# Two chained norms of an embedding stage become one, with a combined root factor

### What does this kernel compute?

```python
h = _L0_tok_ref(x, L0_tok_W)                  # einsum + positions, (8, 1024, 128)
h = jnp.concatenate([h, txt], axis=1)         # (8, 1536, 128)
h = h + _L0_attn_ref(_layernorm(h), ...)      # _layernorm: (x - m) / sqrt(v + 1e-5)
...
# inside _L0_attn_ref:
mu = jnp.mean(inputs, axis=-1, keepdims=True)
var = jnp.var(inputs, axis=-1, keepdims=True)
x = (inputs - mu) * jax.lax.rsqrt(var + EPS) * gamma + beta
q, k, v = x @ Wq.T + bq, x @ Wk.T + bk, x @ Wv.T + bv
```

### What does the change do?

The mean of a normed row is zero and its variance is v/(v+eps), so both norms together divide h - m by sqrt(v*(1+eps) + eps*eps). The second pass over the rows and the buffer `z` are gone, the root is taken once per turn, and the places of the three `parts` of VectorE, of the root on ScalarE and of the signal `s_hread` are other ones.

```diff
@@ -211,7 +211,6 @@
         bvb = sb("bvb", [P, D])
         xt = sb("xt", [F_IN, 2, CH])
         h = sb("h", [P, NT, D])
-        z = sb("z", [P, NT, D])
         z2 = [sb(f"z2_{p}", [P, NT, D]) for p in range(2)]
         st = sb("st", [P, NT, 6])
         mv = sb("mv", [P, NT, 2])
@@ -231,7 +230,7 @@
                 "z_done", "zt_ready", "xn_ready", "qk_ready", "full_ready", "lo_done", "v_ready", "v_done",
                 "var_ready", "std_ready", "chain", "v_store_begun"))
         s_out = [sem(f"em_out_stored{p}") for p in range(2)]
-        links = 2 * (2 * NT + 3)
+        links = 2 * NT + 3
 
 
         def all_turns(eng, turn):
@@ -349,23 +348,20 @@
                 act.sem_inc(s_full, 1)
 
                 def turn(b, p, nth, ahead, here):
-                    def root(n):
-                        act.wait_ge(s_var, 2 * b + n + 3)
+                    def root():
+                        act.wait_ge(s_var, b + 2)
                         act.activation(std[:, :], var[:, :], ACT.Sqrt).then_inc(s_std, 1)
 
                     if ahead and not here:
-                        root(0)
-                        root(1)
+                        root()
                     if here:
                         for k in range(NC):
-                            if ahead and k == NC - 1:
-                                root(1)
                             cols = slice(k * CH, (k + 1) * CH)
                             act.wait_ge(s_zt, NC * b + k + 1)
                             act.activation(xn[:, cols], b_z[:, :], ACT.Identity, bias=g.beta[:, 0:1],
                                            scale=g.gamma[:, 0:1]).then_inc(s_xn, 1)
-                            if ahead and k == 0:
-                                root(0)
+                            if ahead and k == 1:
+                                root()
                             act.wait_ge(s_qk, NC * b + k + 1)
                             act.wait_ge(s_lo, NC * b + k + 1)
                             if k == 0:
@@ -413,26 +409,28 @@
                     dve.wait_ge(s_hpart, 2 * b + 4)
                     dve.sem_inc(s_h0, 1)
 
-                    for n, (src, dst) in enumerate(((h, z), (z, z2[1 - p]))):
-                        for t in range(NT):
-                            ch.add(dve.bn_stats(st[:, t, :], src[:, t, :]))
-                        ch.settle_apart()
-                        for t in range(NT):
-                            ins = dve.bn_aggr(mv[:, t, :], st[:, t, :])
-                            if t == NT - 1:
-                                ch.add(ins)
-                        ch.settle()
-                        dve.tensor_scalar(var[:, :], mv[:, :, 1], EPS, None, ALU.add).then_inc(s_var, 1)
-                        dve.wait_ge(s_std, 2 * b + n + 3)
-                        ch.add(dve.reciprocal(rstd[:, :], std[:, :]))
-                        ch.settle()
-                        for t in range(NT):
-                            ch.add(dve.tensor_scalar(dst[:, t, :], src[:, t, :], mv[:, t, 0:1], rstd[:, t:t + 1],
-                                                     ALU.subtract, ALU.mult))
-                        ch.settle()
-                        dve.sem_inc(s_z if n else s_hread, 1)
-                        if here:
-                            parts(n)
+                    if here:
+                        parts(0)
+                    for t in range(NT):
+                        ch.add(dve.bn_stats(st[:, t, :], h[:, t, :]))
+                    ch.settle_apart()
+                    for t in range(NT):
+                        ins = dve.bn_aggr(mv[:, t, :], st[:, t, :])
+                        if t == NT - 1:
+                            ch.add(ins)
+                    ch.settle()
+                    dve.tensor_scalar(var[:, :], mv[:, :, 1], 1.0 + EPS, EPS * EPS, ALU.mult, ALU.add).then_inc(s_var, 1)
+                    if here:
+                        parts(1)
+                    dve.wait_ge(s_std, b + 2)
+                    ch.add(dve.reciprocal(rstd[:, :], std[:, :]))
+                    ch.settle()
+                    for t in range(NT):
+                        ch.add(dve.tensor_scalar(z2[1 - p][:, t, :], h[:, t, :], mv[:, t, 0:1], rstd[:, t:t + 1],
+                                                 ALU.subtract, ALU.mult))
+                    ch.settle()
+                    dve.sem_inc(s_hread, 1)
+                    dve.sem_inc(s_z, 1)
                     if here:
                         parts(NC - 1)
                     assert ch.n == links
```

### What does the profiler show before the change?

How to read it: one execution, slowest core, us unless ns; L and a number is a source line. 1 busy time by engine, 2 the same in 40 slices (tenths; PEclk the granted TensorE clock), 3 DMA queues, 4 the chain that set the end, 5 groups by cost and what they waited for, 6 DMA issues and landing times. The chain is left out here.

```text
span 4457.4 us, 95970 instructions
## 1 busy us (share of the span) xinstructions
PE 3935.2 (88%) x32578; PEld 2310.9 (52%) x32579; DVE 2802.5 (63%) x5042; ACT 1997.3 (45%) x3485; POOL 805.3 (18%) x832
## 2 busy tenths in 40 slices
PE   5749999999999999999999999999999999740598
PEld 3425554555455545554555455545554555540597
DVE  6746666666666666666666666666666666680244
ACT  2314554554454544554554454544544545210354
POOL 1211111111111111111111111111111111117444
PEclk8769999999999999999999999999999999865799
DMA  3530000000000000000000000000000001365321
GB/s 107 177 113 26 23 23 27 23 22 21 27 23 22 21 29 21 22 21 29 21 22 21 29 21 22 21 29 21 22 21 29 21 24 28 107 212 164 99 82 53
DMA packets 140177, 205.45 MB, mean 46 GB/s; under 512 B 34241, under 2 KB 100128, under 8 KB 138637
## 3 DMA queue, kind: packets, MB, share of 16 engines
q1 hardware_dynamic: 129884, 171.70, 13.1%
q0 software_dynamic: 9808, 27.37, 1.7%
HBM read 128.96 MB, written 85.95 MB: 48 GB/s over the span
## 5 line engine op out<-in xcount | busy, mean ns | idle before, releaser
L789 ACT ACTIVATE pt<-score 128x512 f32<-128x512 f32 x2304 | 1369.0, 597 | 1302.3 <-PE score L566 1284.6
L566 PE MATMUL score<-xh,kt 128*128 128x512 f16 (+9 forms) x7552 | 1834.7, 299 | 49.5 <-DMA xh<-nmh 30.1
L845 DVE TENSOR_REDUCE part_max<-pre 128x1 f32<-128x512 f32 x2340 | 1554.3, 688 | 439.0 <-PE pre L629 361.7
L566 PE MATMUL score<-xl,kt 128*128 128x512 f16 (+9 forms) x3776 | 1115.1, 298 | 0.0
L566 PEld LDWEIGHTS score<-xh,kt 128*128 128x128 f16 x7552 | 716.9, 98 | 472.2 <-DMA xh<-nmh 78.3
L629 PE MATMUL pre<-kt,xh 126*128 126x512 f16 (+10 forms) x4355 | 879.7, 284 | 22.7 <-ACT xh L768 14.2
L629 PEld LDWEIGHTS pre<-kt,xh 126*128 126x128 f16 (+1 forms) x4355 | 371.7, 106 | 422.2 <-DVE part_max L845 160.9
L576 PE MATMUL o_bank<-pt,vo 128*32 128x512 f32 x4608 | 534.2, 596 | 0.0
L879 POOL TENSOR_TENSOR af<-ta,tb 128x512 f32<-128x512 f32 x195 | 246.9, 1266 | 1468.5 <-DVE tb L824 1439.1
L882 POOL TENSOR_TENSOR dgl<-dt,dgh 128x387 f16<-128x387 f32 x260 | 240.3, 924 | 1376.6 <-ACT dgh L772 1376.6
L566 PEld LDWEIGHTS score<-xl,kt 128*128 128x128 f16 x3776 | 371.2, 99 | 194.6 <-issue 27.4
(11 more groups left out here) (196 smaller groups left out, 3912.6 us busy)
## 6 DMA issues: line engine op xcount, KB each, us to landing
kt<-k_parts SPq DMA_DIRECT2D x195, 96.0 KB, 2.9
routed_rows<-in_blank SPq DMA_DIRECT2D x64, 225.8 KB, 3.1
ex_rows<-routed_rows SPq DMA_DIRECT2D x56, 258.0 KB, 2.7
vo<-v_rows SPq DMA_DIRECT2D x65, 192.0 KB, 2.4
v_rows<-vals SPq DMA_DIRECT2D x8, 1536.0 KB
q<-q_parts SPq DMA_DIRECT2D x66, 96.0 KB, 2.0
xh<-q_parts SPq DMA_DIRECT2D x130, 48.0 KB, 2.9
xl<-q_parts SPq DMA_DIRECT2D x130, 48.0 KB, 2.3
```

What stands on the lines that cost most here:

```text
L566: ins = pe.matmul(out[:, x - lo:y - lo], w, r, start=(i == 0), stop=(i == len(passes) - 1))
L789: act.activation(pt[:, TC * ((GROUPS * nth + n // TC) % TURNS) + n % TC, :], score[n % 3][:, :], ACT.Exp).then_inc(s_exp, 1)
L845: dve.tensor_reduce(part_max[:, n:n + 1], pre[PLACE[n] % 2][:, :], AX.X, ALU.max).then_inc(s_max, 1)
```

### What were the times without the change?

| What | Value |
| --- | --- |
| time, median of 3 | 4454.0 us (4452.11 to 4454.49) |
| profiled execution, time and span | 4459.09 us, 4457.4 us |
| PE, VectorE, ScalarE busy over the span | 88%, 63%, 45% |
| first store of q of each full turn, us | 74.67, 102.73, 129.25, 155.28, 180.71, 205.05, 231.45, 248.98 |
| first load of the attention stage, us | 264.83 |

### Did it help?

The edit hardly moved the run time (+0.41%).

The changed kernel takes 4473.09 us (median of 6 runs, 4470.53 to 4478.54) beside 4454.24 us (4452.11 to 4458.6) for the kernel before: the ratio is 1.0041, 95% interval 1.0029 to 1.0053. It is slower, by 18.9 us. The profiled execution of after took 4470.53 us, its span is 4468.8 us.

The account below looks back on a forecast made before the run. Attention (TensorE over 90% busy) was untouched; only embedding turns of about 26 us, no engine full, could move. Opening 4, first full turn 2.5, five steady turns 5, last 3: 14 us less, less 1 for chance: 4441 us, range 4432 to 4451.

Parts of the forecast that it names:

- The wait of the third chunk on the second root goes: Steady embedding turn: the third chunk's wait on the second root, 2.26 us on ScalarE, was to disappear.
- VectorE idles behind the matmuls of chunk 0, and the load then waits for z2: Steady turn: VectorE, done with h at 105.15, idles until about 111.3; the load, issued at 119.87 before, also awaits z2.
- z2 comes 21 to 23 us after the turn's copy: Steady turn, copy at 100.02: adds, statistics and a scaling of 3.2 to 5.1 us put z2 at 121 to 123.
- Landing plus transpose put the next copy near 25 us: End of a steady turn: after z2, load landing and transpose put the next copy near 125; the turn falls by 1 us.
- the rival case: Embedding turns: TensorE at low clock through all chunks, z2 at 124.5, turns of 27.5 us, about 4457 us; slower: chance 0.05.
- The opening gains 4 us, the first full turn 2.5, the last turn 3: Embedding stage: gains of 4 us in the opening, 2.5 in the first full turn, 3 in the last with a norm.
- The terms of the sum: Embedding stage: opening 4, first full turn 2.5, five steady turns 5, last turn with a norm 3; stated as 14 us.
- The 13 us forecast: Whole kernel: 14 us less from the embedding stage, less 1 for chance, giving 4441 us.
- the limit of storing h and loading into the same buffer: Steady embedding turn: the store loop itself was said to allow about 24.5 us a turn.

### Why was the prediction wrong?

The main cause: the change made the load of the next row wait for the end of the norm that it had moved to the end of the turn. In the kernel before, h was read for the last time by the first norm, and from the second full turn on the load went out as soon as the store of h had landed. With one norm, the last reader of h is the scaling that writes z2, and two value adds that wait for TensorE were put ahead of it. The load left 23.5 to 24.8 us into the turn, no longer 15.2 to 20.0 us, TensorE waited for it in each of six turns (20.9 us in all), and a turn took 29.3 us where it took 26.2. The proof is in both directions: with a second buffer for h, so that the load need not wait for z2, and all else as changed, the kernel was 12.9 us faster than the kernel before (ratio 0.9967, 0.9956 to 0.9978; in its trace 6.8 us gained in the opening, 4.6 in the six turns, 2.0 lost behind them); the kernel before with nothing but that signal given later was 29.1 us slower (1.0064, 1.0047 to 1.0081).

Point by point:

- *The wait of the third chunk on the second root goes.* Right for the one turn it was read from, and worth little in sum. Before, TensorE's wait at the third chunk was 4.32 us in two of six turns and 1.95 in the other four; after, it was 1.98 to 2.80 in all six. All its waits for xn over the six turns fell only from 29.2 to 28.0 us.
- *VectorE idles behind the matmuls of chunk 0, and the load then waits for z2.* Right as a mechanism: VectorE idled 6.40 us ahead of the add at 117.06, and the load at 128.06 came 0.3 us after the scaling.
- *z2 comes 21 to 23 us after the turn's copy.* Too low: it came after 23.2 to 24.5 us, 24.1 on average. The shortest was the one of the six turns whose first eight embedding matmuls ran at TensorE's high clock (copy at 161.97, scaling from 180.11 to 185.20); the second eight ran at the low one there too. The scaling took 4.97 to 5.12 us in every full turn, the upper end of what was allowed for.
- *Landing plus transpose put the next copy near 25 us.* This is the step that failed: it left 2 to 4 us between z2 and the next copy, and the six turns took 4.8 to 5.4, 5.2 on average. In the turn of the copy at 161.97 the scaling ended at 185.20, the load was issued at 185.50, the transposes began at 189.32 and the next copy at 190.42. The prediction allowed about 3 us for the landing (the medians of the two loads in the trace of before are 2.6 and 3.1 us), but the text load is issued 0.6 us after the one of x, TensorE starts 3.2 us after that, and its transposes take another 1.1 us. Together the two steps give the turn: 24.1 + 5.2 = 29.3 us, where the prediction had 25. Each was short by about 2 us, and as the load closes the loop, both are paid in every turn. The trace of before had the price: a load issued at 198.31 with TensorE waiting for it until 202.32.

```profile
198.31 0.41 SPq L251 DMA_DIRECT2D x<-in_x  x1
```

- *The low clock was kept for the rival case, all three chunks at the low level, z2 at 24.5 us and a turn of 27.5.* The low level was usual, but not through all chunks: in the turn of the copy at 103.30 the granted clock was 0.50 over the embedding and 1.00 from 117 to 127.5 us, over the second and third chunk. The first eight embedding matmuls took 2.07 us at 104.03, after a wait of 4.9 us for the load ahead of the turn's transposes, and 1.16 us in the steady turn of before at 100.74; h was ready 7.35 us after the copy, where it had been 5.13. z2 then came 24.5 us after the copy as in the rival case, but the turn took 24.5 + 5.2 = 29.7 us, for the chain behind z2 was priced too low there too. In five of the six turns of after these first matmuls took 2.07 us, in the kernel before in two of six. The granted clock over the six turns was 0.75 of full speed, 0.79 before. The low level went with the waits: after the one wait of 1.24 us the first matmuls ran at the high level, after those of 2.57 us and more at the low one. No run sets the clock apart from the wait.
- *The opening gains 4 us, the first full turn 2.5, the last turn 3.* The opening gained 2.5 us, the stretch from the last turn's copy on 1.8; the opening shows the same chain, 5.3 us from load (39.18) to copy (44.49). The 2.5 for the first full turn were stated without a working; that turn grew by 2.75 us, from 26.57 to 29.32. The terms of the sum add to 14.5, of which it used 14.

Granted clock and engine times over the six turns of each kernel; the columns are the stretch and its length, busy time (and count) of PE, PEld, VectorE, ScalarE and GpSimd, then the granted clock, the DMA share and GB/s. In order: before, changed, the adds put last with the root early, and two buffers of h:

```profile
46.99:203.94 156.95, 112.36 (x432) 72.77 (x432) 120.45 (x498) 58.45 (x102) 37.38 (x18) 0.79 0.47 146
```

```profile
44.49:220.28 175.79, 117.58 (x432) 76.40 (x432) 80.17 (x271) 56.96 (x96) 38.44 (x18) 0.75 0.43 136
```

```profile
44.78:193.05 148.27, 103.97 (x432) 67.03 (x432) 75.13 (x270) 57.52 (x96) 38.41 (x18) 0.85 0.51 161
```

```profile
40.15:192.54 152.39, 110.16 (x432) 71.48 (x432) 79.38 (x270) 57.08 (x96) 39.25 (x22) 0.81 0.52 163
```

VectorE's 40 us or more saved show in all three kernels with one norm; the length of the turns follows when the load leaves. The 13 us forecast were near what one norm is worth when its place does not hold the load: with the value adds behind the scaling and the root behind the first chunk's xn, the kernel was 14.1 us faster than before. That nearness is in part luck, for in its trace the opening gained 2.2 us, the six turns 8.7 and the rest of the stage nothing, not 4, 7.5 and 3. There the turns took 24.7 us, near the 24.5 that the prediction read as the limit of storing h and loading into the same buffer; TensorE waited for that load in three of the six, 8.7 us in all. The work saved on VectorE came back as waiting: over the six turns it stood idle for TensorE for 68.6 us there, and for 24.9 us in the kernel before.

### What carries over to other kernels?

When a change drops an intermediate buffer, look for the signal that the intermediate's writer used to give: the source buffer now has a later last reader, and the load that refills it starts later. Price such a chain from the issue of the load to the first instruction that uses the data, as the trace shows it in a turn that did wait (5 us here), and not from a median of landing times (2.6 and 3.1 us). Work that waits for another engine belongs behind the last read of a buffer that a load is waiting to fill.

### What did the runs show of the hardware?

- A wait for a load can cost TensorE more than the wait. In the changed kernel its granted clock was 1.00 (2.4 GHz) from 117 to 127.5 us; after a wait of 4.39 us for the load it was 0.50 (1.2 GHz) from 131.8 to 140 us, and the eight embedding matmuls at 133.70 took 2.07 us. After a wait of 1.24 us it was 1.00 from 161 to 164 us, and the eight at 162.71 took 1.15 us. The wait need not be for a load: in the kernel before, the eight at 74.28 took 2.07 us as well, after 3.12 us idle for a copy of VectorE. The Trainium skill, page "TensorE: Matmul & The Clock Gate", section "Part 1: The HAM clock gate", says that an idle TensorE falls back to the lower level and that work releases it; the trace agrees.
- The scaling of twelve tiles on VectorE took 3.16 us alone (at 35.88 in the changed kernel) and 5.12 us at 122.65, where a GpSimd subtraction of 2.18 us began at 123.96: the longest of the twelve instructions took 2.29 us, the median 0.34. The Trainium skill, page "SBUF — State Buffer", section "Terms", says that VectorE and GpSimd hold a shared port pair by turns, for a whole instruction; the 1.96 us more are near the length of the GpSimd instruction. The one scaling that is left met GpSimd in every full turn (4.97 to 5.12 us); in the kernel before, one of the two of each turn did (4.70 to 5.05 us, the other 3.16 or 3.17).
